# Indirect gathers of a graph network: clearings between them taken out, the third of a group held for a landing, index copies moved forward

### What is the reference?

```python
# L0: two convolutions, widths 64 and 128 (the 64-wide side is what is gathered)
msg = h[src] * norm[:, None];  agg = segment_sum(msg, dst)
# L1: one sum
aggregated = segment_sum(x[src], dst)
# L2: five layers with edge attributes
m = relu(h[src] + edge_attr);  agg = segment_sum(m, dst)
# L3: two attention convolutions, 4 heads of 32
alpha = einsum("ehc,ehc->eh", q[dst], k[src] + e) / sqrt(C)
w = softmax of alpha over the edges of one dst
out = segment_sum((v[src] + e) * w, dst)
```

### Which lines change?

In both loops the clearings of `idle` are gone, with the tile. Ahead of the third gather of a group, GpSimd now waits until all gathers of the group in front have landed (in the passes from the second group on). In the passes the copy of the next group's list stands behind the second gather, where before it stood behind the third; in the score stages it stays behind the third.

```diff
-    c.idle = sb("idle", [32, GROUP, P])
...
+            def landed(i, g):
+                done = i * (16 * GROUP) if g == 0 else (i + 1) * (16 * GROUP)
+                _hold(e, c.gathered[(g - 1) % RING], done, c.tick_pool)
             index(0, 0)
             with _loop(e, 0, ROUNDS) as i:
                 for g in range(RING):
                     _hold(e, c.index, i * RING + g + 1, c.tick_pool)
                     for r in range(GROUP):
+                        if r == 2:
+                            landed(i, g)
                         e.indirect_dma_start(gbuf[:, g, r, :], None, table,
                                              bass.IndirectOffsetOnAxis(ap=c.idx[:, g, r:r + 1], axis=0)
                                              ).then_inc(c.gathered[g].sem, 16)
                         if r == 2:
                             index(i + (g + 1) // RING, (g + 1) % RING)
-                        else:
-                            e.memset(c.idle[:, r if r < 2 else 2 + g % 2, :], 0.0)
...
             def fetch(i, n):
                 _hold(e, c.index, q_of(i, n) + 1, c.tick_pool)
                 for r in range(BUNCH):
+                    if r == BUNCH - 1 and n > -LEAD:
+                        _hold(e, c.drawing[draw(n - 1)], uses(i, n - 1, DRAWS), c.tick_pool)
                     e.indirect_dma_start(gbuf[:, draw(n), r, 0:width], None, table,
                                          bass.IndirectOffsetOnAxis(ap=c.pick[:, draw(n), r:r + 1], axis=0)
                                          ).then_inc(c.drawing[draw(n)].sem, 16)
-                    if r < BUNCH - 1:
-                        e.memset(c.idle[:, r, :], 0.0)
-                index(i, n + 1)
+                    if r == 1:
+                        index(i, n + 1)
```

### What does the profiler show before the change?

One profiled execution on the slowest core, in us unless ns is written; L12 is line 12 of the kernel. 1 busy time (PEld: TensorE's weight loads), 2 busy tenths in 40 slices (PEclk: granted clock), 3 DMA queues, 4 the chain that ended last, 5 costly groups with the idle time before them and its releaser, 6 DMA issues. The chain is left out here.

```text
span 10080.3 us, 261628 instructions
## 1 busy us (share of the span) xinstructions
PE 7060.5 (70%) x61807; PEld 5978.0 (59%) x61808; DVE 5553.2 (55%) x14938; ACT 4597.0 (46%) x11428; POOL 7042.9 (70%) x11106
## 2 busy tenths in 40 slices
PE   4636657767876886887788688688756666556665
PEld 3525545546774775775777677577545555345554
DVE  6835544434445555555555555555636666556667
ACT  0023333324325545554544554555446666356664
POOL 1667777777777774774775677477388886588883
PEclk7558879878997998998899899899857878667777
DMA  1245543334445664664664566466356665356663
GB/s 43 75 115 159 157 128 96 95 88 141 114 112 152 194 193 127 191 191 131 189 192 145 176 194 190 132 193 189 101 149 184 189 182 153 113 166 182 184 193 102
DMA packets 1224483, 1511.26 MB, mean 150 GB/s; under 512 B 206846, under 2 KB 806434, under 8 KB 1207895
## 3 DMA queue, kind: packets, MB, share of 16 engines
q1 hardware_dynamic: 1016374, 1055.75, 33.9%
q0 software_dynamic: 207712, 450.99, 17.4%
HBM read 1276.37 MB, written 229.67 MB: 149 GB/s over the span
## 5 line engine op out<-in xcount | busy, mean ns | idle before, releaser
L1979 POOL DMA_INDIRECT rings<-rows_key,pick x2682 | 2668.2, 995 | 996.5 <-POOL pick L1973 688.0
L2001 ACT ACTIVATE rings<-iota,pairs 128x128 f32<-128x128 f32 x3576 | 1170.7, 390 | 2175.6 <-PE part L2071 2116.7
L2106 PE MATMUL wide<-bigDEF,bigC 128*128 128x128 bf16 (+2 forms) x32256 | 1954.5, 222 | 284.9 <-DVE bigC L2192 142.0
L2106 PEld LDWEIGHTS wide<-bigDEF,bigC 128*128 128x128 bf16 x32256 | 1809.9, 104 | 452.4 <-issue 402.2
L2071 PE MATMUL part<-rings 128*128 128x128 f32 (+1 forms) x7152 | 1189.6, 309 | 988.6 <-DVE bigDEF L2217 404.5
L1233 POOL DMA_INDIRECT bigDEF<-rows_key_value,idx x1664 | 1634.3, 982 | 295.3 <-issue 228.3
L2217 DVE TENSOR_TENSOR bigDEF<-bigDEF,part 128x128 f32 (+1 forms) x3576 | 1013.5, 283 | 1326.9 <-PE part L2071 717.1
L2071 PEld LDWEIGHTS part<-rings 128*128 128x128 f32 (+1 forms) x7152 | 979.2, 198 | 1153.1 <-issue 1073.1
L1979 POOL DMA_INDIRECT rings<-rows_hidden,pick x894 | 883.4, 988 | 333.6 <-POOL pick L1973 229.4
L2128 PE MATMUL lump<-bigDEF,bigC 128*128 128x256 f32 x3840 | 965.4, 396 | 24.8 <-DVE bigDEF L2178 23.1
L1344 PE MATMUL part<-bigB,rings 128*128 x3328 | 698.8, 374 | 356.4 <-DVE bigDEF L1431 212.6
(11 more groups left out here) (426 smaller groups left out, 11010.5 us busy)
## 6 DMA issues: line engine op xcount, KB each, us to landing
bigC<-sheaf_hots SPq DMA_DIRECT2D x1152, 256.0 KB
rings<-in_attr SPq DMA_DIRECT2D x2235, 64.0 KB
bigC<-sheaf_attr SPq DMA_DIRECT2D x120, 1024.0 KB
walk_value<-bigDEF SPq DMA_DIRECT2D x416, 256.0 KB, 3.0
rings<-walk_value SPq DMA_DIRECT2D x416, 256.0 KB
rings<-sheaf_steps SPq DMA_DIRECT2D x192, 256.0 KB
sheaf_hots<-bigC SPq DMA_DIRECT2D x192, 256.0 KB
bigB<-sheaf_hots SPq DMA_DIRECT2D x192, 256.0 KB
```

The source lines that it names most:

```text
L1979: e.indirect_dma_start(gbuf[:, draw(n), r, 0:width], None, table, bass.IndirectOffsetOnAxis(ap=c.pick[:, draw(n), r:r + 1], axis=0)).then_ ...
L2001: e.activation(to[:, r, :], c.iota[:, :], ACT.Abs, bias=c.relL[:, bass.ds(q * BUNCH + r, 1)], scale=-1.0).then_inc(c.near.sem, 1)
L2106: last = e.matmul(to, hot, terms, start=x < LOT and x % batch == 0 and j == 2, stop=x >= MARCH - LOT, skip_group_check=True)
```

### How long did it take before?

| | |
|---|---|
| time, median of 3 | 10087.87 us (10079.34 to 10093.1) |
| profiled execution | 10082.17 us, span 10080.3 us |
| mean granted TensorE clock | 0.821 |
| busy: PE, PEld | 7060.5 us (70%), 5978.0 us (59%) |
| busy: DVE, ACT | 5553.2 us (55%), 4597.0 us (46%) |
| busy: POOL | 7042.9 us (70%) |
| indirect gathers of the passes (L1979) | 2682 + 894, 2668.2 + 883.4 us busy |
| indirect gathers of the score stages (L1233) | 1664, 1634.3 us busy |
| clearings in the passes (L1983) | 2384, 547.2 us busy |
| hardware DMA queue, software DMA queue | 33.9%, 17.4% of 16 engines |

### Did it help?

Faster: a run takes 4.4% less time than it did.

| | before | after |
|---|---|---|
| time, median of 8 | 10085.75 us (10069.42 to 10093.1) | 9639.97 us (9626.21 to 9648.65) |
| profiled execution | 10082.17 us, span 10080.3 us | 9624.1 us, span 9622.2 us |
| mean granted TensorE clock | 0.821 | 0.837 |

The ratio is 0.9559, 95% interval 0.9548 to 0.9569: 446 us less.

What follows compares the result with a forecast made beforehand. The prediction took GpSimd to pace all ten gather loops. Gains of 270 us (edge and plain passes), 180 us (64-wide) and 80 us (score) sum to 530 us, less about 80 us, giving 9640 us, range 9350 to 9980.

Steps and rivals of the forecast that it cites:

- GpSimd paces all ten gather loops: All gather loops: GpSimd issues without a pause for data, an edge group in 4.80 us, and VectorE waits for its rows.
- The 64-wide passes were put at 0.6 us for both: Two 64-wide passes, 298 groups: 0.6 us won a group, 180 us.
- a clearing gives only 0.1 us: Between two gathers: a clearing taken out gives about 0.1 us, since gathers with nothing between still stand 0.30 us apart.
- the moved copy lets GpSimd do a group in about 3.8 us: Passes: the list copy's 0.79 us wait falls under the third gather; GpSimd's group takes about 3.8 us, nearly 1 us less.
- TensorE forbids less than about 4.1 us in an edge pass: Edge passes: TensorE, already busy 508 of 600 us, allows no group under about 4.1 us.
- whatever is over 2.8 us of landing time is lost: Edge passes, new wait: the next two gathers take 2.8 us; any landing time beyond that is lost.
- The landings had been put at 2 to 5 us: Edge passes, DMA share 0.64: rows estimated to land 2 to 5 us after their issue.
- a score group gains a satisfied wait and wins 0.2 us: Score stages, 416 groups of four: three clearings go, a satisfied wait comes; 0.2 us a group, 80 us.
- the five edge passes and the plain one win 0.3 us a group: Five edge passes and plain 128-wide pass, 894 groups: 0.3 us won a group, 270 us.
- 80 us for interplay: Whole kernel: about 80 us taken off the summed gains for the order that loops share and TensorE's clock.
- The way by which the time could have risen: Edge passes: landings of 4.5 us on the mean stop GpSimd each group, 10430 us; slower by over 0.2%: chance 0.11.

### Why the time fell by 446 us, and why the forecast of it held

The main cause is the list copy. In the kernel before, GpSimd copied the next group's list behind the third gather and then sat 0.79 us before it issued the gather that reads it, in each group of the loops (917.4 us before 1192 gathers); with the copy moved behind the second gather, and nothing else changed, the kernel took 9521.39 us in place of 10085.81 us, 564 us less. Leaving out the clearings alone gave 290 us (9795.9 us). Both together, without the new wait, gave 879 us (9206.74 us), about the sum of the two. The new wait for a landing takes 433 us of that back, since the change as a whole stands at 9639.97 us; put alone into the kernel before it cost 272 us. So the change is two gains and one loss, and the loss is half of the gains.

About 0.5 us of the 0.79 us stands there only inside the loops: in the first five groups of each pass, which are written out without a loop, the same copy and gather stand 0.27 us apart. No run waited in another way, so how much of the gain a cheaper wait would have brought is open.

The forecast was 9640 us, and its account went as follows.

- That GpSimd paces all ten gather loops. Right for seven passes and the score stages, wrong for the first 64-wide pass, which also makes the one-hots: it stays at 4.9 us a group in every kernel, without the wait too (4.88 us), because there TensorE waits for VectorE (137.4 us), VectorE for the transfers of the sheaf steps (135.2 us) and GpSimd itself for TensorE to free a buffer (120.1 us). The 64-wide passes were put at 0.6 us for both, 180 us; one gave 0.70 us a group and the other nothing, 98 us together.
- That a clearing gives only 0.1 us, since gathers with nothing between stand 0.30 us apart in place of 0.39 us. Right: two clearings less made a group 0.2 us shorter. It is worth more in the sum than it looks, because every group of nine of the ten loops gets it.
- That the moved copy lets GpSimd do a group in about 3.8 us. Right: without the wait the plain and the second 64-wide pass run at 3.91 and 3.93 us.
- That TensorE forbids less than about 4.1 us in an edge pass, from its busy time of 508 of 600 us. Missed: without the wait an edge group takes 3.97 us. TensorE's busy time for a group is itself not fixed. It was 4.04 us at a granted clock of 0.91 in the kernel before (508/600 of 4.77 us) and is 3.82 us at 0.99 without the wait (433/450 of 3.97 us), so the floor sank as the engine's gaps closed.
- That in edge passes whatever is over 2.8 us of landing time is lost. The mechanism was right and the allowance was off. From the end of the group in front to the third gather GpSimd needs 2.85 us, but a gather that has waited starts only 0.78 us after the landing, so a landing is late from 2.07 us on, which is about the median. By the landings of the trace, the part over 2.07 us comes to 0.51 us a group on the mean in an edge pass of the kernel after, the part over 2.85 us to 0.27 us; from the second gather to the third it is 0.95 us there, 0.6 us over the 0.35 us that copy and gaps need. Part of the rest is four stops in each pass that ended 3.2 us behind the landing and not 0.78 us. The landings had been put at 2 to 5 us; most lie at the low end (median 2.1 us, mean 2.4 us), and 1 in 10 takes 4.2 us or more.
- That a score group gains a satisfied wait and wins 0.2 us. Missed: three clearings less give 0.18 us, but about one wait in three is not satisfied (143 of 414), and the waits cost 0.11 us a group; 25 us were won in place of 80 us.
- That the five edge passes and the plain one win 0.3 us a group, 270 us. The edge passes won 0.31 us a group (233 us), the plain pass 98 us in place of 45 us.

The terms came to 530 us, less 80 us for interplay; the loops gave 454 us. The total is closer than its parts: too much for the first 64-wide pass and the score stages, too little for the plain pass, and a deduction that stood for no measured thing. That it came out within 1 us is luck. Within the edge passes two misses also cancel, a floor by TensorE that was put too high and a wait that was priced too low. The way by which the time could have risen, GpSimd stopped in each group by late landings, does exist: it is the 433 us. It needed landings of 4.5 us on the mean to win, and the mean was 2.4 us.

That the new wait costs by being unsatisfied and not by being there is shown by aiming it one group further back: with nearly as many waits in the program the kernel took 9197.17 us, a ratio of 0.9133 where the change without the wait has 0.9128. The wait does keep gathers from piling up a little: in an edge pass the mean landing came 2.4 us after the last gather with it and 2.7 us without it. But those 0.3 us were not worth the stops that bought them.

The wait costs less in the plain 128-wide pass, with the same gathers: 0.12 us a group there against 0.48 us in an edge pass. No run tried why, but the traces point to one transfer. Only the edge passes load edge attributes beside the gathers, and those of a sheaf come once in six groups as one load of 1 MB. After the change the two groups whose gathers go out beside and right behind that load land after 3.2 us on the mean and the other groups after 2.1 us, where the plain pass has 2.0 us; 285 of the 387 us for which third gathers of edge passes stopped lie right behind these two. The DMA share is 0.69 in an edge pass and 0.47 in the plain one. A kernel with this load cut into pieces, or with it left out, would test it.

The usual landing in an edge pass comes 2.1 us (the median) after GpSimd's 0.95 us of issuing the gather are over. The Trainium skill, DMA: Bandwidth & Descriptors, section Anatomy of one DMA, gives about 2.0 us and the bytes over 436 bytes a nanosecond for one DMA, by which I estimate 2.15 us for the 64 KB of a gather. Counted from the end of the issue, the trace is close to that; counted from its start it shows about 3.1 us.

### What carries over to other kernels?

When one engine issues a whole chain, look at each of its waits for whether something can be issued while it runs: in this kernel's loops a small copy that the next instruction reads costs its 0.2 us and 0.8 us more if it stands directly ahead of its reader, and nearly nothing one gather earlier. Compare such a wait with the same wait elsewhere in the trace: it was 0.27 us in code written out without the loop. A wait that is meant as a brake should aim at something old enough to be nearly always done, by the measured landing time and the engine's own restart time together: here 2.1 + 0.8 us against 2.85 us was too tight, and one group further back, about 3.9 us more, made it free. Test the parts of a combined change one by one, since a total that comes out as forecast can hide a part that loses as much as another part wins.

### What did the runs show of the hardware?

- In the loops of this kernel GpSimd starts an indirect gather 0.78 to 0.80 us after the event that it waited for, whether that is the end of its own list copy or the landing of a transfer. In the written-out groups ahead of the loops the same two waits take 0.26 to 0.27 us. With no wait in its way a gather starts 0.30 us after the last gather and 0.16 us after a clearing or a copy.
- GpSimd is busy for 0.95 to 0.96 us (the medians of the kernel before) with the gather of 128 rows, whether a row has 256 bytes, 512 bytes or 1 KB.
- Gathers of 64 KB land 2.1 us after their issue on the mean, and 3.2 us in the two groups beside and right behind a load of 1 MB, in the edge passes after the change.
- TensorE's granted clock rose as its gaps closed. In the edge passes it was 0.91 at 85% busy before, 0.95 at 89% after, and 0.99 at 96% without the wait, which is to say that nearly the whole stretch was at the upper of its two levels, 2.4 GHz; in a 64-wide pass it went from 0.89 at 75% busy to 0.98 at 80%. The Trainium skill, TensorE: Matmul & The Clock Gate, part 1, says that the clock is set by how busy the engine has been, and the traces agree. So taking idle time from an engine ahead of TensorE also makes the matmuls cheaper: TensorE's busy time fell from 7060.5 us to 6891.0 us after the change, and to 6740.8 us without the wait, for the same matmuls.
